# Requests, copies and transposes reordered in the first stage of an eight-core attention and selection kernel

### What does this kernel compute?

```python
xn = layernorm(x)                       # x (4, 4096, 1024), over the last axis
q, k, v = split(xn @ Wqkv.T + bqkv)     # 16 heads of 64; attention runs over
scores = mask + q.k / 8                 # axis 0: 4 by 4 for each position
s = (softmax(scores) @ v) @ Wproj.T + bproj
logits = xn @ sel_w.T + sel_b           # 1024 outputs x 8 components
comp = xn @ comp_w.T + comp_b           # 8 components x 1024 outputs
g = silu(comp at the component whose logit is largest)
return x + s * g
```

### What does the change do?

GpSimd requests one of the first eight weight pieces as each of the x tiles 2, 3, 4, 5, 6, 7, 9 and 11 has landed, where it had requested all eight after tile 2. In a step of VectorE's first loop the copy of a turned tile and the inverse root come ahead of the next tile's statistics, and the copy of tile 3 is taken one step sooner. ScalarE begins with a square root of `eps_t` into a spare column, which loads its table. Five tiles instead of four are scaled and turned before the first matmul group, and the places of later scalings and transposes among the groups move as the two new functions say.

```diff
--- before.py
+++ after.py
@@ -92,6 +92,20 @@
     return 24 + (c - 2) * 12 + comp * 4 + tb
 
 
+def turned_behind(tb, i):
+
+    k = i - 1 if tb == 0 else i
+    return 4 * tb + 4 + k if (1 if tb == 0 else 0) <= k < 4 and tb < 3 else None
+
+
+def scaled_ahead(tb, i):
+
+    t = 4 * tb + {1: 6, 2: 7, 4: 8, 5: 9}.get(i, NT)
+    if tb == 0:
+        t = {0: 5, 2: 6, 3: 7, 4: 8, 5: 9}.get(i, NT)
+    return t if t < NT else None
+
+
 def build_program():
     nc = bass.Bass("TRN2", target_bir_lowering=False)
 
@@ -126,7 +140,7 @@
     eps_t = sb(es0, "eps_t", [128, 1], F32)
     bn6 = sb(es0, "bn6", [128, 2, 12], F32)
     mv = sb(es0, "mv", [128, NT, 2], F32)
-    std = sb(es0, "std", [128, NT], F32)
+    std = sb(es0, "std", [128, NT + 1], F32)
     rstd = sb(es0, "rstd", [128, NT], F32)
     nmr = sb(es0, "nmr", [128, NT], F32)
     prod = sb(es0, "prod", [128, 4, 2048], BF16)
@@ -315,7 +329,7 @@
             return mm
 
         e.wait_ge(const_ok, 6)
-        for t in range(4):
+        for t in range(5):
             tile_transposes(t)
         for tb in range(4):
             e.wait_ge(tr_out, 4 * tb + 4)
@@ -323,8 +337,9 @@
                 if tb == 0:
                     weight_wait(i)
                 qkv_matmuls(i // 3, i % 3, tb)
-                if tb < 3 and i in (1, 2, 4, 5):
-                    tile_transposes(4 * tb + 4 + (1, 2, 4, 5).index(i))
+                t = turned_behind(tb, i)
+                if t is not None:
+                    tile_transposes(t)
         for c in range(2, NC):
             for comp in range(3):
                 weight_wait(c * 3 + comp)
@@ -392,15 +407,16 @@
             e.activation(Fg[:, oc, half, :], Fg[:, oc, half, :], AF.Silu).then_inc(fg_ok, 1)
 
         e.wait_ge(const_ok, 6)
+        e.activation(std[:, NT:NT + 1], eps_t[:], AF.Sqrt)
         square_root(0)
-        for t in range(4):
+        for t in range(5):
             square_root(t + 1)
             normalize(t)
         e.wait_ge(bt_in, 16)
         for tb in range(4):
             for i in range(6):
-                if tb < 3 and i in (0, 1, 3, 4):
-                    t = 4 * tb + 4 + (0, 1, 3, 4).index(i)
+                t = scaled_ahead(tb, i)
+                if t is not None:
                     if t + 1 < NT:
                         square_root(t + 1)
                     normalize(t)
@@ -528,12 +544,14 @@
                             op=ALU.add).then_inc(out_ok, 1)
 
         for step in range(NT + 3):
+            if step >= 3 and step != 6:
+                tile_evict(step - 3)
+            if 1 <= step <= NT:
+                inverse_root(step - 1)
+            if step == 5:
+                tile_evict(3)
             if step < NT:
                 statistics(step)
-            if 1 <= step <= NT:
-                inverse_root(step - 1)
-            if step >= 3:
-                tile_evict(step - 3)
         e.wait_ge(bt_in, 16)
         for j in range(32):
             products(j)
@@ -562,8 +580,10 @@
         e.memset(Zr[0:64, 30:31], 1.0).then_inc(const_ok, 1)
         e.wait_ge(const_ok, 5)
         e.memset(Zr[64:128, 31:32], 1.0).then_inc(const_ok, 1)
-        e.wait_ge(x_in[2], 16)
         for i in range(NPIECE):
+            if i < NRING:
+                t = (2, 3, 4, 5, 6, 7, 9, 11)[i]
+                e.wait_ge(x_in[t % NXT], 16 * (t // NXT + 1))
             if i >= NRING:
                 j = i - NRING
                 if j < 24:
```

### Where does the old version spend its time?

How to read it: one execution, slowest core, us unless ns; L and a number is a source line. 1 busy time by engine, 2 the same in 40 slices (tenths; PEclk the granted TensorE clock), 3 DMA queues, 4 the chain that set the end, 5 groups by cost and what they waited for, 6 DMA issues and landing times.

```text
span 1159.0 us, 14429 instructions; the slowest of 8 cores (1157.6 to 1159.0 us)
## 1 busy us (share of the span) xinstructions
PE 1126.4 (97%) x5376; PEld 511.8 (44%) x5376; DVE 640.0 (55%) x597; ACT 268.5 (23%) x292; POOL 86.0 (7%) x170
## 2 busy tenths in 40 slices
PE   3899999999999999999999999999999999999997
PEld 2444444444444444444444444444444444444443
DVE  5641311367646673766467557656673656355565
ACT  4543333311131113111211221122112211121111
POOL 1010000000000000000000000000000000000000
PEclk9999999999999999999999999999999999999999
DMA  9565222244333343343333334344332225554603
GB/s 238 128 138 100 38 37 37 37 82 74 55 69 59 56 81 56 55 82 60 68 55 63 65 55 80 57 73 64 55 73 37 37 37 118 90 105 76 103 38 109
DMA packets 36436, 85.17 MB, mean 73 GB/s; under 512 B 5520, under 2 KB 5648, under 8 KB 36368
## 3 DMA queue, kind: packets, MB, share of 16 engines
q0 software_dynamic: 23040, 41.95, 25.4%
q1 hardware_dynamic: 13328, 42.29, 13.7%
HBM read 117.52 MB, written 8.65 MB: 109 GB/s over the span
## 4 chain that ended last, share of the span: by engine, by line
PE 96%; DMA 3%; DVE 0%; issue 0%; POOL 0%; ACT 0%; SPq 0%; DVEq 0%; ACTq 0%; POOLq 0%
PE slot L313 81%; PE slot L271 14%; DMA ring<-w 2%; DMA xt<-x 1%; PE aux L281 1%; PE aux L263 0%; POOL ring L574 0%; DVE xnT L439 0%; DVE abuf L523 0%; DVE abuf L527 0%; SPq L211 0%; ACT vA L367 0%; ACT std L352 0%; DVE rstd L432 0%; DVE nmr L434 0%
## 5 line engine op out<-in xcount | busy, mean ns | idle before, releaser
L313 PE MATMUL slot<-xnT,ring 128*128 128x512 bf16 x4096 | 885.2, 379 | 1.0 <-ACT vA L367 1.0
L313 PEld LDWEIGHTS slot<-xnT,ring 128*128 128x128 bf16 x4096 | 400.6, 98 | 484.7 <-issue 1.9
L388 ACT ACTIVATE Cb<-slot,bt 128x1024 bf16<-128x1024 f32 x112 | 124.8, 1114 | 661.7 <-PE slot L313 661.7
L487 DVE SCALAR_TENSOR_TENSOR mask<-slot,bt,Mx 128x1024 uint16<-128x1024 f32 x112 | 143.7, 1283 | 165.7 <-PE slot L313 165.7
L500 DVE COPY_PREDICATED Fg<-mask,Cb 128x1024 bf16<-128x1024 uint16 x112 | 137.4, 1226 | 161.6 <-ACT Cb L388 161.6
L271 PE MATMUL slot<-xnT,ring 128*128 128x512 bf16 x768 | 171.4, 382 | 9.8 <-DVE xnT L439 8.1
L574 POOL DMA_DIRECT2D ring<-w x160 | 84.9, 532 | 1010.9 <-PE slot L313 813.0
L490 DVE SCALAR_TENSOR_TENSOR Mx<-slot,bt,Mx 128x1024 f32<-128x1024 f32 x112 | 143.8, 1284 | 12.8 <-DVE mask L487 1.4
L271 PEld LDWEIGHTS slot<-xnT,ring 128*128 128x128 bf16 x768 | 74.3, 98 | 101.4 <-issue 16.8
L448 DVE TENSOR_TENSOR prod<-qk 128x2048 bf16<-128x2048 bf16 x32 | 37.1, 1220 | 104.4 <-ACT qk L367 99.1
L367 ACT ACTIVATE qk<-slot,bt 128x512 bf16<-128x512 f32 x64 | 43.9, 687 | 75.1 <-PE slot L271 75.1
(11 more groups left out here) (31 smaller groups left out, 116.4 us busy)
## 6 DMA issues: line engine op xcount, KB each, us to landing
ring<-w POOLq DMA_DIRECT2D x160, 256.0 KB, 4.2
abuf<-awgt SPq DMA_DIRECT2D x64, 256.0 KB, 4.4
xt<-x SPq DMA_DIRECT2D x16, 512.0 KB, 9.9
xre<-xf SPq DMA_DIRECT2D x16, 512.0 KB, 10.3
out<-abuf SPq DMA_DIRECT2D x16, 512.0 KB, 3.7
awgt<-Aw SPq DMA_DIRECT2D x8, 32.0 KB, 1.9
bt<-btab SPq DMA_DIRECT2D x1, 80.0 KB, 9.2
```

Source lines behind the costliest of these rows:

```text
L313: mm = e.matmul(ps[:, q * 512:(q + 1) * 512], weight(i)[:, k, :], rows[:, k, tok:tok + 512], start=(k == 0), stop=(k == KC - 1))
L388: e.activation(dst, slot("c", h)[:], AF.Identity, bias=bt[:, col:col + 1]).then_inc(c_out, 1)
L487: e.scalar_tensor_tensor(out=mask[:, n % 2, :], in0=ps[:], scalar=bt[:, col:col + 1], in1=Mx[:, half, :], op0=ALU.add, op1=ALU.is_gt).then ...
```

### How long did it take before?

| | |
|---|---|
| median of 3 runs | 1160.1 us |
| the profiled execution, time / span | 1160.5 / 1159.0 us |
| TensorE busy | 1126.4 us (97%) |
| VectorE, ScalarE busy | 640.0, 268.5 us |
| TensorE busy in 0 to 11.6 us | 0.00 |
| in 11.6 to 22.3 us | 4.05 |
| in 22.3 to 36.5 us | 12.42 |
| in 40.8 to 54.7, 54.7 to 68.4 us | 12.27, 12.35 |
| in 68.4 to 120 us | 51.60 |
| DMA engines' busy share, 5 to 40 us | 0.96 to 1.07 |

### What was expected?

TensorE was taken as the bound, busy 1126.4 of 1159.0 us. About 5 us of waits removed, less 3.6 us given back at the first matmuls, left about 2 us gained: 1158.0 us, between 1154 and 1161.5.

### Faster or slower?

Run time stayed within half a per cent, down by 0.13%.

The changed kernel takes 1158.55 us (median) beside 1160.07: a ratio of 0.9987, 95% interval 0.9981 to 0.9993.

What follows compares the result with a forecast made beforehand.

Steps and rivals of the forecast that it cites:

- The start of the fourth token block decides: TensorE hardly waits from 68.36 us on, so the change is worth what it moves the fourth token block's matmuls.
- The fifth tile in front: Before the first weight matmul: turning tile 4 first moves that matmul from 22.35 to near 26.0 us, giving back 3.6 us.
- Most of the three copy waits go: TensorE's waits of 1.94, 1.94 and 1.05 us for copies into xnT mostly go, about 5 us with the piece.
- Blocks two, three and four start near 40.5, 53.8 and 66.5 us: The sum: these token blocks start there instead of at 40.76, 55.00 and 68.36 us, about 2 us gained.
- Spread requests remove the wait of 1.19 us for the sixth piece: TensorE's 1.19 us wait for a weight piece: spread requests should land piece 5 sooner than 36.4 us.
- The early table load gains almost nothing: ScalarE's first scaling waits for the second tile's statistics, which start when its data land at 8.26 us; almost no gain.

### Why was the prediction right?

**The main cause.** The small gain is what one half of the change left of the other. The new places of scalings and transposes alone, in the kernel before, bring it from 1159.97 to 1153.71 us. VectorE's new order, put on top of them, takes 4.5 us back: with that order undone the changed kernel takes 1154.05 us instead of 1158.55. With scalings and transposes ahead, TensorE waits for scaled tiles (22.3 us in the first stage, 15.5 with the order undone), and these wait for the next tile's statistics, which the new order puts behind a copy and an inverse root. Of the 1.5 us that are left, 1.2 are the early table load's: without it the changed kernel takes 1159.75 us.

- *The start of the fourth token block decides.* It held: in the kernel before, the changed one and six variants the time less that start lies between 1091.6 and 1092.8 us, while the time itself ranges over 6.4 us.
- *The fifth tile in front, behind the square root of tile 5 and the copy of tile 3, delays the first weight matmul from 22.35 to about 26.0 us.* It held: 25.11 us, after a 4.07 us wait for tile 4's scaling. With VectorE's old order put back the wait was 1.44 us and the matmuls started at 21.25. With four tiles in front instead of five the kernel took 1156.37 us, so of the 3.6 us that the prediction put on this delay 2.2 are to be had back by that; tile 4's transposes then stand inside the block, and a wait of 0.90 us for a weight piece appears.
- *Most of the three copy waits go, scaling ends about 0.5 us late instead.* It held: the copy waits (1.94, 1.94, 1.05 us) are gone, and waits for scaling of 0.61, 0.61, 0.20 and 0.61 us stand in their place. They went by the new places of the transposes; copies ahead of statistics are not needed for it, since with the new places alone they went too, and no wait for scaling stood inside the blocks.
- *Blocks two, three and four start near 40.5, 53.8 and 66.5 us, about 2 us gained.* They started at 40.0, 53.3 and 66.2, 2.2 us sooner than before by the two profiles, and the median time fell by 1.5.
- *Spread requests remove the wait of 1.19 us for the sixth piece.* This step failed, though the wait did go, and with it one of 0.54 us for the fifth piece that the prediction had not counted. With all pieces requested together again the ratio to before stayed 0.9987. TensorE simply arrives later: its sixth group starts at 38.27 us, and in the kernel before the piece had landed by 36.49. With VectorE's old order put back, where the matmuls start at 21.25 us, waits for pieces return (1.57 us) in spite of the spread requests. In both kernels the DMA engines are busy through 5 to 40 us (share 1.02 before, 1.01 after), so the requests can change the order of the transfers but hardly what they take in sum. The Trainium skill (DMA: Bandwidth & Descriptors, section "Issuing engines are not separate DMA queues") says that transfers issued from different engines run on the same 16 DMA engines and interleave; the traces agree by that share.
- *The early table load gains almost nothing.* This step failed for the changed kernel: without the early load it takes 1159.75 us, 1.2 us more. The reason given, that the first scaling waits for the second tile's data anyway, read the old order. In the new one those statistics stand behind the inverse root of tile 0, and so behind the table: they start at 9.37 us instead of 7.91. The Trainium skill (ScalarE: Activation LUTs, section "What ACT_TABLE_LOAD costs") gives about 1283 ns for the load and about 1380 ns more to drain at a switch of sets; the trace agrees on the load (1.28 us), and the square root starts 1.30 us after the load does, with no second delay. ScalarE had run nothing ahead of that load, but the changed kernel's two later loads show no drain either: one activation ends at 222.47 us, the load for the exponential starts at 222.49 and the exponential at 223.78, and before the first silu it is 343.33, 343.36 and 344.65. By these rows a switch costs 1.3 us, not the page's 2.7.

The two failed steps hardly touched the sum. The piece's wait went, if for another reason. And the sum seems to have had the early load in it without pricing it: it had tile 3 copied at 21.6 us, and that copy ended at 21.0 in the changed kernel and at 22.5 with the load put back late. So the number was right partly by luck: taken at its word, that the load gains almost nothing, the prediction would have given a gain of about 2 us to the kernel without the early load as well, and that one gains 0.2, which the noise does not tell from nothing.

### What carries over to other kernels?

When several engines pass tiles round a ring, follow one tile through the programs in order before moving anything: whatever stands ahead of the statistics on VectorE stands ahead of the scaling of the tile before, when ScalarE takes the next square root first. Parts of a change that each gain alone (here 6.3 us by the new places of scalings and transposes, 1.5 by VectorE's new order) can together gain next to nothing (0.2 us, and 1.5 with the table loaded early), because once the first has moved the wait to another engine, the second lengthens that wait. So test them apart, and read which engine ends the wait after each.

### What was not expected?

The first weight matmuls run at half pace in all eight kernels. After, weight loads stand 0.43 us apart from 25.1 to 30.1 us, and later matmuls 0.216 (16 from 38.27 to 41.72 us). So 24 matmuls from 25.11 us take 7.6 us up to the next transposes, and 24 from 49.82 take 5.2. The view of the first of these stretches shows a granted clock (PEclk) of 1.00 all the same:

```profile
core 3: us, PE busy (x) PEld busy (x) DVE busy (x) ACT busy (x) POOL busy (x), PEclk, DMA share, GB/s
25.10:32.70 7.60, 7.60 (x27) 2.94 (x25) 2.42 (x6) 3.58 (x6) 0.53 (x1) 1.00 1.06 243
```

TensorE had idled 4.07 us before the last transposes. The Trainium skill (TensorE: Matmul & The Clock Gate, section "Wait — 56ns, not 53.3ns?") gives 426.7 ns between starts of 512-column matmuls at 1.2 GHz and 215.7 at 2.4, and the measured paces agree, so in this stage the granted clock of the profile does not show which level the matmuls ran at. An earlier start of the matmuls did not escape it: with the new places alone, 24 matmuls from 21.49 us took 7.7 us. Reckoned in the same way on every core of the eight kernels, the slow start costs 0.9 to 2.9 us, and it differs from core to core of one kernel by more than from kernel to kernel. So the starts of block four in two single profiles may differ by a microsecond or more for this reason alone, and the kernels are better compared by their median times.
